# Spun products of constants ahead of TensorE's four resumptions, in a two-layer gated attention kernel

## The chip, the cores and the metric

One NeuronCore of one Trainium2 chip. The metric is the time of one execution on the device in microseconds (us), the median over several. TensorE (PE) multiplies matrices into PSUM, whose eight banks hold 128 x 512 fp32 each; VectorE (DVE), ScalarE (ACT) and GpSimd (POOL) work beside it, and SyncE (SP) issues most DMAs. PE's clock stands at one of two levels, 1.2 or 2.4 GHz; the profile shows it as granted clock 0.50 or 1.00.

## What is computed

Four residual sublayers on x of 4 x 512 tokens with 512 features, everything fp32:

```python
x = x + tanh(g_xattn[0]) * L0_xattn(layernorm(x), itok, ctx, ctx, ctx)     # each token's expert: silu(x C) * (x C), then C again
x = x + tanh(g_ffn[0])   * L0_ffn(layernorm(x), ...)                       # top 2 of 8 experts, 512 -> 352 -> 512, silu
x = x + tanh(g_xattn[1]) * L1_xattn(layernorm(x), ctx, ctx, gamma)         # attention in heads over the feature axis
x = x + tanh(g_ffn[1])   * L1_ffn(layernorm(x), ...)                       # dense 512 x 512 plus rank 8 adapters, top 2 of 8
```

In the first sublayer the expert of a token is given by its token id (4 experts, whose three weight matrices are the same slice of the context). In the second a router's scores choose two of eight experts and their softmax gives the gates.

## The kernel before

One program for each engine, written by hand, each with its own order and its own waits on semaphores; nothing is moved by a planner. PE executes its instructions in the order of its block (lines 1329 to 1664), so a wait holds up everything behind it. Tokens go in tiles of 128 rows. A product of full precision is made of three fp32r products of high and low parts (`three`, line 1336); a tile is transposed by four PE transposes of 128 x 128 (`transpose4`, line 1331). The stages, in PE's order:

- Routing of layer 1: the counts (line 1364) and a table of tokens by expert (`table`, line 1367), from which DVE makes the gather's list `tab1`. POOL gathers the token tiles (line 523), DVE takes their statistics (line 954, semaphore `stats_ready`) and normalises them (line 957, `xn_ready`).
- Layer 1: `xT1` transposes tile 0, then `step1` runs over 19 tiles and one more. Each step transposes the activation of the tile before, multiplies this tile by its expert (`product1`, twelve matmuls of 512 columns), transposes the next and multiplies the one before again. ACT copies the transposed tile's high part (line 675), DVE subtracts for the low part (line 1024). Ahead of `step1` PE waits for the context's low parts, `c_lo`, made by POOL and DVE (line 377).
- Router of layer 2: POOL scatters every finished tile to DRAM (line 547, semaphores `scattered`). When all are there SP loads the normalised rows back in four loads (line 429, `n_here`); PE transposes 16 tiles (`nT_of`, in banks 0, 1, 5, 6), scores them (`score`, line 1425) and turns the scores back (`score_back`, line 1433). Then DVE chooses the experts, and PE makes the counts (line 1450) and the second table (line 1457), which gives the gather lists of layer 2 (semaphore `tab_psum`).
- Layer 2: `xT2` transposes the first gathered tile, `step2` runs over 39 tiles in the same manner, with twelve products of 352 columns and six of 512 each; ACT and DVE and POOL split the weights into high and low parts (lines 737, 743, 584, 1115, 1120). Its rows y go to DRAM.
- Attention: POOL gathers the y rows (line 600; the first lands on `y_here[0][0]`), DVE adds them (line 1169), POOL makes the scale, ACT the query `xq` (line 788). PE scores (`score`, line 1519, banks 0 to 3), DVE takes the maximum (line 1187), ACT the exponential (line 800), PE transposes the probabilities (line 1533) and multiplies by the values (line 1550).
- The last sublayer, in part beside the attention's end.

Bank 1 is used by the counts of layer 1, by the router's transposes and by the attention's scores, and at no other time. `ones_b` and `before` are bf16 constants of 128 x 128 (all ones, and ones above the diagonal) which POOL makes at the start (lines 501, 503).

Of the kernel before, what the change touches and what calls it, by code (L numbers as in the profile page):

```python
# [28 lines left out]
P = 128  # L29
B, S, D = 4, 512, 512  # L30
TT = B * S // P
KT = D // P
# [4 lines left out]
NT1 = TT + E1 - 1  # L37
# [63 lines left out]
def program(nc, x, tok, ctx, ctxT, small, gw, w1T, b1, w2T, wall, bw, out):  # L101
    outer = ExitStack()
    with outer:
        def sb(stack, name, shape, dt=F32):
            return stack.enter_context(nc.sbuf_tensor(name, shape, dt))

        def sem(name):
            return outer.enter_context(nc.semaphore(name))

        bank = [outer.enter_context(nc.psum_tensor(f"bank{i}", [P, 512], F32)) for i in range(8)]  # L110
# [9 lines left out]
        ones_b = sb(outer, "ones_b", [P, P], BF16)  # L120
        before = sb(outer, "before", [P, P], BF16)
# [171 lines left out]
        stats_seen, stats_ready, rstd_ready = map(sem, ("stats_seen", "stats_ready", "rstd_ready"))  # L293
# [5 lines left out]
        scattered = [sem(f"scattered{i}") for i in range(2)]  # L299
# [3 lines left out]
        y_here = [[sem(f"y_here{t}_{c}") for c in range(2)] for t in range(PLAIN)]  # L303
# [30 lines left out]
        def buf(tensor, b, n=D):  # L334
            return tensor[:, b * n:(b + 1) * n]
# [51 lines left out]
        def expert2(eng, i):  # L387

            return eng.value_load(texp2[0:1, bass.ds(i, 1)], min_val=0, max_val=E2 - 1)  # L389
# [4 lines left out]
        def second_weights(e, i):  # L394
            return w2[:, bass.ds(e * (HT * D) + i * D, D)]
# [934 lines left out]
        def _(pe):  # L1330
            def transpose4(dst, src):
                for i in range(KT):
                    ins = pe.transpose(dst[:, i * P:(i + 1) * P], src[:, i * P:(i + 1) * P], ident[:, :])  # L1333
                return ins

            def three(pairs, dst, start=True, stop=True):

                n = 0
                for a_hi, a_lo, b_hi, b_lo in pairs:
                    for a, b in ((a_hi, b_hi), (a_hi, b_lo), (a_lo, b_hi)):  # L1340
                        n += 1
                        ins = pe.matmul(dst, a, b, start=start and n == 1, stop=stop and n == 3 * len(pairs))  # L1342
                return ins
# [10 lines left out]
            def table(dst, part, ids, first, last, n):  # L1354

                w = ids.shape[1] // n
                for i in range(first, last):
                    ins = pe.matmul(dst, part[:, i * P:(i + 1) * P], ids[:, i * w:(i + 1) * w], start=i == 0, stop=i == n - 1)
                return ins
# [5 lines left out]
            pe.wait_ge(ids_ready, 1)  # L1365
            pe.wait_ge(sel_ready, 1)
            table(bank[2][:, 0:W1], part1[:, :], id1[:, :], 0, TT, TT).then_inc(tab_psum, 1)


            def xT1(t):  # L1370
                pe.wait_ge(L1.xn_ready, t.i + 1)
                transpose4(bank[3], xn).then_inc(L1.xT_psum, 1)

            def expert1(i):
                e = pe.value_load(texp1[0:1, bass.ds(i, 1)], min_val=0, max_val=E1 - 1)
                return [w[:, bass.ds(e * (KT * S), KT * S)].rearrange("p (j k n) -> p k j n", j=KT, k=KT) for w in (c_hi, c_lo)]

            def product1(hi, lo, weights, dst):
                w_h, w_l = weights
                return three([(hi[:, i * P:(i + 1) * P], lo[:, i * P:(i + 1) * P], w_h[:, i], w_l[:, i])  # L1380
                              for i in range(KT)], dst)

            def step1(k, c, last=2):
                t, p = tile(k, c), tile(k, c - 1)
                if c >= 1:
                    pe.wait_ge(L1.a_ready, p.i + 1)
                    transpose4(bank[5], act).then_inc(L1.aT_psum, 1)
                if last >= 1:
                    w = expert1(t.i)
                    pe.wait_ge(L1.xT_ready, t.i + 1)  # L1390
                    product1(xT_hi, xT_lo, w, bank[4][:, :]).then_inc(L1.p_ready, 1)
                if last >= 2:
                    xT1(tile(k, c + 1))
                if c >= 1:
                    w = expert1(p.i)
                    pe.wait_ge(L1.aT_ready, p.i + 1)
                    if p.i >= 2:
                        pe.wait_ge(x1_done, p.i - 1)
                    product1(aT_hi, aT_lo, w, bank[6 + p.b][:, :]).then_inc(L1.y_ready, 1)
# [3 lines left out]
            pe.wait_ge(c_lo_done, E1 - 1)  # L1403
            for c in range(NT1 + 1):
                step1(0, c, min(2, NT1 - c))


            def nT_of(t):
# [42 lines left out]
            for c in range(4):  # L1451
# [4 lines left out]
                n = 2 * TT  # L1456
                ins = table(bank[7][:, 0:3 * W2], part2[:, :], id2[:, :], c * n // 4, (c + 1) * n // 4, n)
            ins.then_inc(tab_psum, 1)


            def xT2(t):
                pe.wait_ge(L2.gathered[t.b], 16 * (t.r + 1))
                transpose4(bank[3], buf(xg, t.b)).then_inc(L2.xT_psum, 1)

            def step2(k, c, last=2):
                t, p = tile(k, c), tile(k, c - 1)
                if c >= 1:
                    pe.wait_ge(L2.a_ready, p.i + 1)
                    for i in range(HT - 1):
                        pe.transpose(bank[5][:, i * P:(i + 1) * P], act[:, i * P:(i + 1) * P], ident[:, :])  # L1470
                    pe.transpose(bank[7][0:HL, 0:P], act[:, (HT - 1) * P:H2], ident[:, :]).then_inc(L2.aT_psum, 1)
                if last >= 1:
                    pe.wait_ge(L2.xT_ready, t.i + 1)
                    for i in range(KT):
                        if i < KT - 1:
                            pe.wait_ge(w1_lo_pool, 3 * t.i + i + 1)
                        else:
                            pe.wait_ge(w1_lo_done, t.i + 1)
                        x_hi, x_lo = (z[:, i * P:(i + 1) * P] for z in (x2T_hi, x2T_lo))
                        w_h, w_l = (buf(z, i, H2) for z in (w1_hi, w1_lo))  # L1480
                        three([(x_hi, x_lo, w_h, w_l)], bank[4][:, 0:H2], i == 0, i == KT - 1).then_inc(w1_used, 1)
                if last >= 2:
                    xT2(tile(k, c + 1))
                if c >= 1:
                    pe.wait_ge(L2.aT_ready, p.i + 1)
                    if c >= 3:
                        pe.wait_ge(L2.y_copied, p.i)
                    y = bank[6 * (1 - p.b)]
                    for i in range(HT - 1):
                        pe.wait_ge(w2_lo_done, (HT - 1) * p.i + i + 1)  # L1490
                        h_hi, h_lo = (buf(z, i, P) for z in (hT_hi, hT_lo))
                        three([(h_hi, h_lo, buf(w2_hi, i), buf(w2_lo, i))], y[:, :], i == 0, False).then_inc(w2_used, 1)
                    n = HL + 1
                    e = expert2(pe, p.i)
                    pe.wait_ge(hT_last_ready, p.i + 1)
                    pe.matmul(y[:, :], hT_last[0:n, :], second_weights(e, HT - 1)[0:n], start=False, stop=True).then_inc(w2_used, 1)  # L1496
# [10 lines left out]
            step2(0, NT2 - 2)  # L1507
            step2(0, NT2 - 1, 1)
            step2(0, NT2, 0)


            def score(k, u):
# [193 lines left out]
```

## Time and profile before

| | us |
|---|---|
| median of 3 runs | 722.46 |
| lowest, highest | 721.67, 723.29 |
| the profiled execution | 720.81 |
| its span, first to last instruction | 719.1 |
| PE busy in the span | 619.8 (86%) |
| DVE, ACT, POOL busy | 519.6, 409.9, 351.1 |
| mean granted clock of PE | 0.948 |

The profile is of one execution. A matmul's busy time includes the drain of its result, so two that follow each other overlap; what one costs in a row of many is the distance of their starts. In the rows, names are those of the program with buffer numbers left out; most products of PE have the line of the helper that records them (1333 or 1342). The chain of waits follows the work that ended last back from the end of the span, at each step to what released it.

### The profile page before, as it was taken

Reading aid. Unit: us, or ns where it says so; the run is one execution under the profiler, and the core shown is the slowest. Engines: PE = TensorE matmul, PEld = TensorE weight load, DVE = VectorE, ACT = ScalarE, POOL = GpSimd, SP = SyncE. Lnnn points to the kernel's source line nnn. Section 1 sums busy time; section 2 is a strip of 40 time slices with the busy share of each in tenths; the row PEclk is TensorE's granted clock in tenths of the full one; section 3 lists DMA queues with packets and bytes.
Section 4 is the critical chain, followed back from the end, with each engine's and each line's share of the span. In section 5 each row is a group of like instructions: output and inputs, shape, how many; then the busy total and the mean of one; then the engine's idle time right before and its main releaser. Section 6 shows DMA issues by size and latency. Waiting matters only on the chain.

```text
span 719.1 us, 16333 instructions
## 1 busy us (share of the span) xinstructions
PE 619.8 (86%) x4815; PEld 476.7 (66%) x4816; DVE 519.6 (72%) x995; ACT 409.9 (57%) x861; POOL 351.1 (49%) x453
## 2 busy tenths in 40 slices
PE   2399999965449999999999955999999999869997
PEld 2288888844347877787877832667766766647775
DVE  8667777642666888888888857788788887665643
ACT  5123333322256878778787834788887878642310
POOL 4636665440076777767777626366455421231200
PEclk9999999996758999999999995999999999999999
DMA  6324565528813323333232236354454521000112
GB/s 235 103 94 168 178 246 185 204 107 326 337 54 117 117 88 107 98 101 103 88 117 88 94 118 138 78 105 90 100 92 93 107 44 45 2 0 30 59 59 88
DMA packets 32358, 82.75 MB, mean 115 GB/s; under 512 B 4477, under 2 KB 4477, under 8 KB 31550
## 3 DMA queue, kind: packets, MB, share of 16 engines
q1 hardware_dynamic: 20718, 50.26, 19.8%
q0 software_dynamic: 11600, 31.99, 17.6%
q8 instruction: 21, 0.34, 0.2%
q14 instruction: 19, 0.16, 0.1%
HBM read 59.43 MB, written 24.38 MB: 117 GB/s over the span
## 4 chain that ended last, share of the span: by engine, by line
PE 67%; DVE 13%; issue 7%; ACT 5%; DMA 3%; POOL 2%; DVEq 2%; ACTq 1%; SPq 0%; POOLq 0%
PE bank L1342 34%; PE bank L1550 7%; PE bank L1519 7%; PE bank L1533 6%; PE bank L1333 5%; PE bank L1496 3%; PE bank L1563 2%; ACT w_hi L743 2%; DVE w_lo L1120 2%; POOL id L385 1%; DVEq L389 1%; ACT act L762 1%; DVE hT_lo L1133 1%; DVE st L952 1%; DVE pT L1194 1%
## 5 line engine op out<-in xcount | busy, mean ns | idle before, releaser
L584 POOL TENSOR_TENSOR w_lo<-w,w_hi 128x352 fp32r<-128x352 f32 x117 | 107.5, 946 | 49.9 <-ACT w_hi L737 49.8
L800 ACT ACTIVATE prob<-bank,negm 128x512 f32<-128x512 f32 x128 | 87.0, 688 | 34.3 <-DVE negm L1187 32.0
L1187 DVE TENSOR_REDUCE negm<-bank 128x1 f32<-128x512 f32 x128 | 81.8, 681 | 7.0 <-PE bank L1519 5.9
L1519 PE MATMUL bank<-kraw,xq 64*128 64x512 f32 x256 | 73.7, 649 | 13.3 <-ACT xq L788 13.3
L737 ACT ACTIVATE w_hi<-w 128x704 fp32r x78 | 61.8, 793 | 34.6 <-PE bank L1342 28.6
L518 POOL TENSOR_SCALAR ve<-mv 128x1 f32<-128x1 f32 x51 | 11.3, 221 | 136.2 <-DVE mv L1182 74.9
L1550 PEld LDWEIGHTS bank<-pT,vraw 128*64 128x64 f32 x1024 | 57.0, 138 | 12.2 <-issue 12.1
L1194 DVE COPY pT<-bank 128x512 f32<-128x512 f32 x64 | 43.9, 686 | 28.9 <-PE bank L1533 28.9
L1550 PE MATMUL bank<-pT,vraw 128*64 128x128 f32 x1024 | 63.0, 277 | 0.0
L1533 PEld LDWEIGHTS bank<-ident,prob 64*128 64x128 f32 x1024 | 38.6, 141 | 36.7 <-issue 36.7
L1342 PE MATMUL bank<-w_hi,x2T_hi 128*128 128x352 f32 x156 | 54.4, 348 | 1.4 <-DVE x2T_lo L1109 1.4
L1120 DVE TENSOR_TENSOR w_lo<-w,w_hi 128x512 fp32r<-128x512 f32 x78 | 50.8, 689 | 1.3 <-ACT w_hi L743 1.3
L1342 PE MATMUL bank<-w_hi,x2T_lo 128*128 128x352 f32 x156 | 51.0, 327 | 0.0
L1342 PE MATMUL bank<-w_lo,x2T_hi 128*128 128x352 f32 x156 | 50.8, 326 | 0.0
L1533 PE MATMUL bank<-ident,prob 64*128 64x64 f32 x1024 | 46.3, 230 | 4.7 <-DVE pT L1194 2.0
L1115 DVE TENSOR_TENSOR w_lo<-w,w_hi 128x352 fp32r<-128x352 f32 x39 | 45.9, 1177 | 3.1 <-ACT w_hi L737 3.1
L743 ACT ACTIVATE w_hi<-w 128x512 fp32r x78 | 46.7, 624 | 2.0 <-PE bank L1342 0.3
L523 POOL DMA_INDIRECT xg<-xx_dram,tab x39 | 42.0, 1077 | 10.5 <-DVE grow L1104 4.8
L566 POOL DMA_INDIRECT xs<-y_dram,row x26 | 41.6, 1599 | 7.3 <-issue 5.7
L1109 DVE TENSOR_TENSOR x2T_lo<-bank,x2T_hi 128x512 fp32r<-128x512 f32 x39 | 27.0, 692 | 23.5 <-ACT x2T_hi L747 23.5
L1333 PE MATMUL bank<-ident,xn 128*128 128x128 f32 x140 | 21.5, 298 | 24.9 <-DMA xn<-xx_dram 12.6
L808 ACT ACTIVATE pT<-bank 128x512 f32<-128x512 f32 x64 | 38.3, 598 | 6.6 <-PE bank L1533 6.0
(234 smaller groups left out, 1661.3 us busy)
## 6 DMA issues: line engine op xcount, KB each, us to landing
y_dram<-ysb SPq DMA_DIRECT2D x39, 256.0 KB, 2.1
w<-w1T_in SPq DMA_DIRECT2D x8, 704.0 KB, 4.2
craw<-ctxT_in SPq DMA_DIRECT2D x4, 1024.0 KB, 8.1
xn<-xx_dram SPq DMA_DIRECT2D x4, 1024.0 KB, 8.4
xs<-xx_dram SPq DMA_DIRECT2D x4, 1024.0 KB, 8.4
kraw<-ctx_in SPq DMA_DIRECT2D x16, 256.0 KB, 2.7
vraw<-ctxT_in SPq DMA_DIRECT2D x16, 256.0 KB, 2.7
out<-res SPq DMA_DIRECT2D x16, 256.0 KB, 2.0
```

The source lines that it names most:

```text
L584: pool.tensor_tensor(buf(w1_lo, i, H2), first_weights(e, i), f32(buf(w1_hi, i, H2)), ALU.subtract).then_inc(w1_lo_pool, 1)
L737: sc.activation(w1_hi[:, i * H2:(i + 2) * H2], first_weights(e, i, 2), copy).then_inc(w1_hi_done, 1)
L743: sc.activation(buf(w2_hi, i), second_weights(e, i), copy).then_inc(w2_hi_done, 1)
L800: sc.activation(prob[:, j * S:(j + 1) * S], score_bank(u, r), ACT.Exp, bias=negm[:, j:j + 1], accum_out=esum[:, i:i + 1]).then_inc(s_exp, 1)
L1120: v.tensor_tensor(buf(w2_lo, i), second_weights(e, i), f32(buf(w2_hi, i)), ALU.subtract).then_inc(w2_lo_done, 1)
L1187: v.tensor_reduce(negm[:, m % RING:m % RING + 1], score_bank(u, r), X, ALU.max, negate=True).then_inc(s_max, 1)
L1194: v.tensor_copy(pT_half(u, 1), bank[5][:, :]).then_inc(pT_ready[1], 1)
L1333: ins = pe.transpose(dst[:, i * P:(i + 1) * P], src[:, i * P:(i + 1) * P], ident[:, :])
L1342: ins = pe.matmul(dst, a, b, start=start and n == 1, stop=stop and n == 3 * len(pairs))
L1519: pe.matmul(score_bank(u, r), xq[head(r), t.b * D + i * P:t.b * D + (i + 1) * P], kraw[head(r), t.b * D:(t.b + 1) * D], start=True, stop=T ...
L1533: ins = pe.transpose(bank[4 + h][:, (r * KT + i) * DH:(r * KT + i + 1) * DH], prob[head(h), p:p + P], ident[head(h), head(h)])
L1550: ins = pe.matmul(bank[6 + t.b][head(r), q * P:(q + 1) * P], vraw[:, v:v + DH], pT_of(u, r, i), start=i == 0, stop=i == KT - 1)
```

## The change

A helper `spin(n)` in PE's program issues n matmuls of the constant `before` with `ones_b`, read four times over as 512 columns, into bank 1; nobody reads the result. It is called at four places: after the table of layer 1, behind a wait for the first tile's statistics (10 matmuls); after the last product of layer 1, behind waits for all scatters (12); after the table of layer 2 (10); and after layer 2, behind a wait for the first gathered y rows (11). The rest of the program is as it was.

```diff
+            def spin(n):
+
+                many = ones_b[:, :].unsqueeze(1).to_broadcast([P, KT, P])
+                for _ in range(n):
+                    pe.matmul(bank[1][:, :], before[:, :], many, start=True, stop=True)
+
             def three(pairs, dst, start=True, stop=True):
...
             table(bank[2][:, 0:W1], part1[:, :], id1[:, :], 0, TT, TT).then_inc(tab_psum, 1)
+            pe.wait_ge(stats_ready, 1)
+            spin(10)
...
                 step1(0, c, min(2, NT1 - c))
+            pe.wait_ge(scattered[0], 16 * ((NT1 + 1) // 2))
+            pe.wait_ge(scattered[1], 16 * (NT1 // 2))
+            spin(12)
...
             ins.then_inc(tab_psum, 1)
+            spin(10)
...
             step2(0, NT2, 0)
+            pe.wait_ge(y_here[0][0], 16)
+            spin(11)
```

## Rows read from the trace of the kernel before

**Rows 1.** The page's slices: busy tenths and granted clock, 40 slices of the span.

```profile
PE   2399999965449999999999955999999999869997
...
PEclk9999999996758999999999995999999999999999
```

**Rows 2.** The chain of waits: start us, us, what (engine, tile, line, count).

```profile
26.55 2.20 DVE c_lo L377
...
29.86 4.66 PE bank L1342 x12
...
36.70 3.02 PE bank L1342 x12
...
179.74 1.80 PE bank L1333 x16
...
215.73 3.90 PE bank L1342 x12
...
222.09 2.00 PE bank L1342 x12
...
437.53 2.06 PE bank L1519 x3
...
454.85 0.91 PE bank L1519 x4
```

**Rows 3.** Timeline around point 1: start, us, engine, line, out<-in, count, idle before.

```profile
22.59 0.18 DVE L954 BATCH_NORM_AGGREGATE mv<-st 128x2 f32<-128x6 f32 x1
...
26.60 1.12 PE L1333 MATMUL bank<-ident,xn 128*128 128x128 f32 x4 [12.27 <-DVE xn L957]
...
27.82 0.60 ACT L675 ACTIVATE xT_hi<-bank 128x512 fp32r<-128x512 f32 x1 [11.06 <-PE bank L1333]
...
30.88 0.63 PE L1342 MATMUL bank<-c_hi,xT_lo 128*128 x1
...
31.30 0.63 PE L1342 MATMUL bank<-c_hi,xT_hi 128*128 x1
```

**Rows 4.** Timeline at point 2, PE's first work after layer 1.

```profile
169.17 5.70 PE L1333 MATMUL bank<-ident,xn 128*128 128x128 f32 x32 [12.62 <-DMA xn<-xx_dram]
```

**Rows 5.** Timeline ahead of point 3: PE's count, table and first gathered tile.

```profile
191.00 1.03 PE L1351 MATMUL bank<-marks,ones_b 128*128 128x120 bf16 x15
...
205.01 3.67 PE L1358 MATMUL bank<-id,part 128*128 128x120 f32 x16 [0.73 <-POOL id L385]
...
213.23 1.09 PE L1333 MATMUL bank<-ident,xg 128*128 128x128 f32 x4 [4.55 <-DMA xg<-xx_dram,tab]
```

**Rows 6.** Windows: stretch, length, busy us (count) by engine, granted clock, DMA.

```profile
169.20:173.20 4.00, 4.00 (x19) 4.00 (x20) 1.04 (x2) 1.19 (x2) 0.00 (x0) 0.50 1.05 390
173.40:177.00 3.60, 3.60 (x33) 2.59 (x32) 1.60 (x4) 2.00 (x4) 0.00 (x0) 1.00 1.10 416
215.80:221.00 5.20, 4.67 (x16) 4.20 (x16) 0.53 (x1) 2.05 (x3) 2.40 (x4) 0.50 0.76 243
...
437.50:446.30 8.80, 8.16 (x46) 4.21 (x48) 4.71 (x8) 4.79 (x13) 6.16 (x8) 0.50 0.75 178
446.40:449.70 3.30, 1.27 (x22) 0.68 (x20) 3.23 (x6) 1.40 (x4) 0.72 (x1) 1.00 0.67 102
449.80:453.10 3.30, 3.30 (x20) 1.80 (x20) 2.17 (x5) 3.30 (x9) 1.99 (x4) 0.50 0.17 64
...
646.20:647.70 1.50, 0.00 (x0) 0.00 (x0) 0.69 (x1) 0.77 (x2) 1.31 (x4) 1.00 0.00 0
647.80:651.10 3.30, 3.30 (x8) 1.93 (x9) 0.00 (x0) 0.00 (x0) 0.77 (x1) 0.50 0.00 0
```

**Rows 7.** The tile xn: SP's loads of it (first and last start), and their landing.

```profile
L429 SPq DMA_DIRECT2D xn<-xx_dram x4: 382/508/931, 164.0 to 165.5; - x4
...
DMA to landing us min/median/max: 5.1/8.4/13.2
```

**Rows 8.** Timeline ahead of point 4: DVE's first addition of gathered y rows.

```profile
432.25 0.68 DVE L1169 TENSOR_TENSOR xs<-xs,yt 128x512 f32<-128x512 f32 x1
```

## The prediction

> **What bounds the kernel now.** I read the slices of the page first [rows 1]: TensorE (PE) is busy nine tenths or more in most of them, and the granted clock is full except in three places, in slices 9 to 12, counted from 0, of 18 us each (162 to 234 us), in slice 24 (431 to 449 us) and, too short to show there, near 648 us [rows 6]. Then the chain of waits [rows 2]: from 29.86 us to the end of layer 1 it runs over PE products, 3.02 us for the second twelve matmuls, after 4.66 for the first. A change is therefore worth something where PE itself stands last in the chain and runs at half clock. Where PE stands still for a load or for another engine, it can be given work for nothing, as long as that work ends before the wait does.
>
> The four points of the change are PE's resumptions after its longest waits: 26.60 us after 12.3 us idle [rows 3], 169.17 after 12.6 [rows 4], 213.23 after 4.6 [rows 5], and 437.53, in slices 23 and 24, where the page has PE half busy [rows 1, 2]. At three of them the clock rows show 0.50 (the 1.2 GHz level) when PE resumes: 0.50 from 169.2 to 173.2 with PE busy throughout, 1.00 (2.4 GHz) from 173.4; 0.50 from 215.8 to 221.0; 0.50 from 437.5 to 446.3 [rows 6]. At the first point the record has no entry and reads 1.00, but the starts of the products lie 0.42 us apart [rows 3], against 0.25 a little later (3.02 us by twelve) [rows 2]. So it too starts at half clock.
>
> **What is added.** 43 products of two constants, 512 columns each, in four groups (10, 12, 10, 11). Nothing is removed, moved or read differently; no DMA is added, and SP's, POOL's, ACT's and DVE's queues are as before. Two costs are to be settled: how long a group lasts, and what waits behind it in PE's queue.
>
> Price of one spun product: before shows no bf16 product with 512 columns. Lower neighbour: the fp32r product of 512 columns at half clock, 0.42 us from start to start [rows 3]. Upper neighbour: the fifteen bf16 products of the count, 1.03 us for 120+112+...+8 = 960 columns, 1.07 ns a column, so 0.55 us for 512 [rows 5]; these are short, each pays its own weight load. I take 0.42, the row with the same number of columns, and half of it once the clock is up. Groups then last at most 4.2, 5.0, 4.2 and 4.6 us.
>
> Point 1: the wait added is for the first tile's statistics, done at 22.59+0.18 = 22.77 us [rows 3]; the transposes behind it need the normalised tile, which is made later from the same statistics, so the wait itself holds nothing up. 22.77+4.2 = 27.0 us against 26.60 when the transposes could start: 0.4 us late. What hides it: DVE is at the subtraction c_lo until 26.55+2.20 = 28.75 us [rows 2] and takes the transposed tile only then; the transposes ended at 27.72 and ACT's copy, begun at 27.82, at 28.42 [rows 3]. Slack 0.3 us; if that cover were gone, 0.4 us at most. I take 0.1 lost.
> Point 2: PE waits for the same scatters as SP, whose loads go out at 164.0 us [rows 7]; 164.0+5.0 = 169.0 against 169.17, when the first load is in [rows 4]. Cost nothing.
> Point 3: the table products end at 205.01+3.67 = 208.68; +4.2 = 212.9 against 213.23, when the gathered tile is in [rows 5]. Cost nothing.
> Point 4: the wait is for the first gathered y rows. DVE, which waits for the same, added them at 432.25 [rows 8], so they were in by then; 432.25+4.6 = 436.9 at the latest, against 437.53 [rows 2]. Cost nothing.
>
> **What is gained, if the clock is up when the real work starts and stays up.**
> Point 1: the first twelve products take 4.66 us, the second twelve 3.02 [rows 2]: 1.6 us. Behind it the chain is PE through layer 1, so the gain passes on.
> Point 2: 32 transposes take 5.70 us [rows 4]; sixteen take 1.80 at full clock [rows 2], so 2.1 us could go. But the fourth load is late next: issued by 165.5, landing 13.2 us later [rows 7], 178.7 us. Its transposes began at 179.74 in the chain [rows 2]; 0.9 us is all that can be won, and behind it the chain runs through the scores to DVE unchanged.
> Point 3: 3.90 us against 2.00 for twelve products [rows 2], and four transposes of 1.09 us [rows 5] at about half: 1.9+0.5 = 2.4 us. Late next are ACT's w_hi and act, which follow the products and shift with them.
> Point 4: the first scores hold DVE's maximum up by 2.06 us; four score instructions take 0.91 at full clock [rows 2], so about 1.0 us. After that ACT and DVE take turns with PE and the start-up is theirs as much as PE's.
> Ceiling: 1.6+0.9+2.4+1.0 = 5.9 us.
>
> **What stays of it.** Two rows speak of keeping the clock. It rose at 446.4 and was back at 0.50 by 449.8, after 3.3 us in which PE was busy for 1.27. And it read 1.00 from 646.2 to 647.7 with PE idle, then 0.50 from 647.8 on, just when twelve products resumed [rows 6]. So a pause of 1.5 us, or a sparse stretch, can be enough, and the added group doesn't reach all the way to the dense work: at point 1 there are four transposes and then 29.86-27.72 = 2.1 us of nothing; at point 3 four transposes and then 215.73-214.32 = 1.4 us; at point 4 at least 437.53-436.9 = 0.6 us, more if the rows come sooner, then scores in bursts. Only at point 2 does dense work follow at once. How long after the resumption the clock rises also differs: 4.1 us at 169.2, 5.3 at 215.7, 8.9 at 437.5 [rows 2, 6]. A group of 4 to 5 us may thus see the rise at its middle or at its end. I take: point 2 nearly all, 0.8 (between 0.2 and 0.9); point 3 three fifths, 1.5 (0 to 2.4); point 1 less than half, 0.7, minus the 0.1 lost (-0.1 to 1.6); point 4 0.3 (0 to 1.0). Sum 0.6+0.8+1.5+0.3 = 3.2 us. The three middle values are choices between the ends, made by the length of the pause.
>
> What the Trainium skill says here speaks against a part of it: its page "TensorE: Matmul & The Clock Gate", Part 4 (PE-mode transpose), has the full clock not engage for transposes, which don't count as a busy PE in the same way. The trace doesn't agree: from 169.20 to 173.20 PE did nothing but transposes, and at 173.40 the clock was 1.00. I go by the row; what the rule would make of the time is the third rival.
>
> The profiled execution took 720.81 us (span 719.1), 1.65 below the median 722.46 of the runs shown, and its sum would be 717.6; against the median it is 722.46-3.2 = 719.3 us, the forecast.
>
> **Rivals.**
> 1. The clock is held across every pause. For: PE works through most of each pause's neighbourhood. Against: the fall after 1.5 us of idling. Ceiling 5.9 us: 716.6 us.
> 2. The clock is lost in the pauses at points 1, 3 and 4, and only point 2 pays, less the late transposes: 0.8-0.1 = 0.7 us, 721.8 us. For: the two falls in [rows 6]. Against: at point 3 the pause is short and the tables run up to the group.
> 3. Transposes neither raise nor hold the clock. Then it falls within point 2's transposes (perhaps 0.4 us won), and at points 1 and 3 the gap is the transposes and the pause together, 2.8 us: lost. 722.1 us. Against: the rise at 173.4. This is what the page named above comes to.
> 4. Slower: the groups overrun. If a spun product takes 0.55 us and the clock stays down meanwhile, the groups last 5.5, 6.6, 5.5 and 6.1 us: point 1 ends at 28.3, 1.7 late, 0.3 of it hidden; point 3 at 214.2, 1.0 late; point 2 at 170.6, hidden behind the fourth load; point 4 at the latest at 438.4, up to 0.9 late. With nothing won, 1.4+1.0 = 2.4 to 3.3 us more: about 725 us. It decides from 0.38 us a product at point 1 (3.8 us by ten), 0.43 at point 2, 0.45 at point 3. Against: 0.42 in the row of the same width.
> 5. It does nothing: constants in an unread bank don't raise the clock. Then only the 0.1 lost: 722.6 us. No row of before speaks for that.
>
> **How the numbers follow.** Forecast 719.3 with its own spread 717.5 to 721.0: 0.60. Rival 1: 0.15. Rival 2: 0.13. Rival 3: 0.03. Rival 4: 0.06. Rival 5: 0.03. A measurement of this kernel can tell about 0.2%, 1.4 us, from no change. Forecast and rival 1 are beyond that, 0.75; rivals 2, 3 and 5 within, 0.19; rival 4 slower, 0.06. The range takes in the ceiling and rival 2, with some of the runs' own spread of 0.8 us on either side: 716.3 to 722.1.
>
> **What would show each step.** In the profile of the changed kernel the four groups stand as 10, 12, 10 and 11 matmuls of bf16; their start-to-start times, 0.42 and then half of it, show the price and the moment of the rise. The first transposes should start no later than 27.0 and 213.3. At point 1 the first twelve products should fall from 4.66 towards 3.0; at point 2 the 32 transposes from 5.70 towards 4, and the last sixteen should start with their load near 178.7 minus what layer 1 gained; at point 3 the twelve from 3.90 towards 2.0. If the clock reads 0.50 or the spacing 0.42 again once dense work begins, rival 2 holds there. Wrong would make it above all the pauses: each is settled by a clock that I can't see for the changed order of work, and a later start-up of the attention loop could shift its own falls either way.

## The result, and the profile after

| | before | after |
|---|---|---|
| median, 20 runs each, us | 722.77 | 717.28 |
| ratio (95% interval) | | 0.9941 (0.9924 to 0.9958) |
| profiled execution, us | 720.81 | 715.91 |
| its span, us | 719.1 | 714.1 |
| mean granted clock | 0.948 | 0.962 |

One of the 20 executions of before took 844.52 us, counts as slow and is left out of the ratio. The ratio is 4.3 us won (3.0 to 5.5); the forecast said 3.2. It isn't the quotient of the two medians, which lie 5.5 us apart; here and below, "won" is what the ratio makes of the median of before. The executions spread more than the other 19 of before (719.9 to 724.8): 712.7 to 723.4 us, and within the kernel the quick ones have the higher mean clock (712.73 us at 0.964, 723.41 at 0.933).

The page's slices of the changed kernel, against [rows 1]: the second slice has PE at 5 for 3, where the first group stands; the dip of the clock at slices 9 to 12 is a slice shorter, and slice 24 is at 8 for 5.

```profile
PE   2599999957568999999999955999999999769997
...
PEclk9999999997659999999999998999999999999999
```

The chain of waits of the changed kernel, against [rows 2] (PE's helper for products has moved to line 1348, for the scores to 1533):

```profile
22.92 4.45 PE bank L1340 x10
...
29.89 3.04 PE bank L1348 x12
...
35.13 3.02 PE bank L1348 x12
...
162.26 8.51 DMA xn<-xx_dram
170.82 2.87 PE bank L1333 x16
...
215.34 3.30 PE bank L1348 x12
...
221.10 1.98 PE bank L1348 x12
...
436.43 1.11 PE bank L1533 x3
```

Layer 1's first twelve products take 3.04 us instead of 4.66, layer 2's 3.30 instead of 3.90, and the first scores 1.11 instead of 2.06. At the router the chain has a new piece: a load of xn, waited for until 170.82, where PE's transposes stood at 169.17 before.

The timeline of PE at the four points, against [rows 3 to 5]:

```profile
22.92 4.45 PE L1340 MATMUL bank<-ones_b,before 128*128 128x512 bf16 x10 [8.55 <-DVE mv L954]
27.16 1.06 PE L1333 MATMUL bank<-ident,xn 128*128 128x128 f32 x4
...
161.87 4.24 PE L1340 MATMUL bank<-ones_b,before 128*128 128x512 bf16 x12 [7.45 <-DMA xx_dram<-xs,put]
166.99 1.94 PE L1333 MATMUL bank<-ident,xn 128*128 128x128 f32 x16 [0.88 <-DMA xn<-xx_dram]
170.82 2.87 PE L1333 MATMUL bank<-ident,xn 128*128 128x128 f32 x16 [1.89 <-DMA xn<-xx_dram]
...
208.54 4.37 PE L1340 MATMUL bank<-ones_b,before 128*128 128x512 bf16 x10
213.29 0.63 PE L1333 MATMUL bank<-ident,xg 128*128 128x128 f32 x4 [0.38 <-DMA xg<-xx_dram,tab]
...
430.03 4.76 PE L1340 MATMUL bank<-ones_b,before 128*128 128x512 bf16 x11 [6.94 <-DMA yt<-y_dram,row]
436.43 1.99 PE L1533 MATMUL bank<-kraw,xq 64*128 64x512 f32 x8 [1.65 <-ACT xq L788]
```

The groups last as costed: ten products from 22.92 to the next start at 27.16 is 0.42 us each. What stands behind groups 2 to 4 (transposes, and at point 4 the scores) still waits for its inputs (0.88, 0.38, 1.65 us), so nothing was held up there; at point 1 the transposes began 0.56 us later than before and the products at 29.89 instead of 29.86.

The clock in the stretches that answer to [rows 6]:

```profile
164.90:168.90 4.00, 3.12 (x22) 2.09 (x20) 0.69 (x1) 0.97 (x2) 0.00 (x0) 1.00 1.00 348
168.90:170.80 1.90, 0.03 (x1) 0.00 (x0) 0.69 (x1) 0.22 (x1) 0.00 (x0) 1.00 1.05 402
171.80:175.10 3.30, 3.30 (x18) 1.69 (x15) 1.38 (x2) 0.91 (x2) 0.00 (x0) 0.50 1.16 443
...
212.70:216.00 3.30, 1.51 (x9) 1.08 (x9) 1.34 (x2) 0.60 (x1) 3.15 (x4) 1.00 0.40 88
216.20:219.40 3.20, 3.20 (x13) 2.81 (x11) 0.52 (x1) 1.44 (x2) 1.47 (x3) 0.50 0.94 326
...
434.60:436.40 1.80, 0.18 (x1) 0.00 (x1) 1.57 (x3) 0.81 (x1) 1.53 (x3) 1.00 0.13 18
436.50:446.00 9.50, 5.47 (x57) 2.66 (x59) 7.60 (x13) 5.88 (x15) 6.89 (x8) 1.00 0.75 184
```

At the router the clock was up for the first sixteen transposes, PE then stood 1.9 us waiting for the second load, and from 171.7, 0.9 us after it had gone on, the clock was at 0.50. At layer 2 it was up for the transposes and four of the twelve products, then down again. At the attention it rose before the scores and stayed.

To see where the 5.0 us of span went I cut the kernels into stages at fixed instructions, from the starts in each timeline: layer 1 from the first tile's statistics (line 954) to its last residual (1014), router from SP's first load (429) to DVE's first scores (1068), layer 2's head from there to its first y copy (1125), its body to the query (788), the rest to the end. The experiments below are in the same table.

| kernel (groups) | layer 1 | router | layer 2 head | body | attention and last |
|---|---|---|---|---|---|
| before | 134.0 | 22.6 | 40.8 | 209.2 | 282.5 |
| after (1, 2, 3, 4) | 131.8 | 24.8 | 39.7 | 209.1 | 278.7 |
| e1 (1) | 131.8 | 22.9 | 40.9 | 209.2 | 282.5 |
| e2 (2) | 134.2 | 22.1 | 42.5 | 209.2 | 281.8 |
| e3 (3) | 133.6 | 22.4 | 38.7 | 209.5 | 280.9 |
| e4 (4) | 133.4 | 22.9 | 41.0 | 209.2 | 279.5 |
| e5 (1, 2, 3) | 134.4 | 21.5 | 38.7 | 210.4 | 280.1 |
| e6 (waits only) | 133.3 | 23.0 | 40.9 | 209.2 | 282.4 |
| e7 (4 with 18) | 133.2 | 22.9 | 40.8 | 209.5 | 278.7 |
| e8 (1, 3 bridged) | 131.8 | 22.3 | 38.9 | 209.5 | 280.5 |
| e9 (all, 1 and 3 bridged, 4 with 18) | 131.6 | 21.5 | 38.8 | 210.0 | 278.5 |
| e10 (e9 without 2) | 131.8 | 23.0 | 38.8 | 209.6 | 279.9 |
| e11 (all doubled) | 134.0 | 22.7 | 40.2 | 209.6 | 283.0 |
| e12 (1 bridged) | 132.1 | 23.3 | 42.6 | 209.8 | 281.0 |

In the pair before and after: -2.2, +2.2, -1.1, -0.1, -3.8. The forecast's own terms were 0.6, 0.8, 1.5 and 0.3. So in this one execution the router lost what layer 1 had won, and the attention's start won most. How far one execution goes can be read from the cells without a group of their own: layer 1 takes 133.2 to 134.2 us there, the router 22.3 to 23.3, layer 2's head 40.8 to 42.6, the last stage 280.1 to 282.5. Nor are the profiled executions typical: those of e3 and e9 are the fastest of their kernels, that of e2 is among its slowest. The experiments ask which of this is the rule and which the one execution.

### The profile page after: what moved, and what is told of

Its sections match the earlier page's. It is cut to its first block, busy times and chain, and to the rows that moved or that the text cites. A ratio compares the mean times of both kernels' runs of the same rounds, so it can differ in the third digit from the quotient of the medians.

```text
span 714.1 us, 16420 instructions
## 1 busy us (share of the span) xinstructions
PE 628.9 (88%) x4858; PEld 476.8 (67%) x4859; DVE 519.6 (73%) x995; ACT 409.5 (57%) x861; POOL 351.5 (49%) x453
## 4 chain that ended last, share of the span: by engine, by line
PE 66%; DVE 13%; issue 7%; ACT 6%; DMA 3%; POOL 2%; DVEq 2%; ACTq 1%; SPq 0%; POOLq 0%
PE bank L1348 34%; PE bank L1564 7%; PE bank L1533 7%; PE bank L1547 5%; PE bank L1333 4%; PE bank L1508 3%; PE bank L1577 2%; ACT w_hi L743 2%; DVE w_lo L1120 2%; DMA xn<-xx_dram 1%; POOL id L385 1%; DVEq L389 1%; ACT act L762 1%; DVE st L952 1%; DVE hT_lo L1133 1%
## 5 line engine op out<-in xcount | busy, mean ns | idle before, releaser
L1533 PE MATMUL bank<-kraw,xq 64*128 64x512 f32 x256 | 69.7, 617 | 1.6 <-ACT xq L788 1.6
L1348 PE MATMUL bank<-w_hi,hT_hi 128*128 128x512 f32 x78 | 34.4, 441 | 6.6 <-DVE hT_lo L1133 6.3
```

The source lines that it names most:

```text
L1533: pe.matmul(score_bank(u, r), xq[head(r), t.b * D + i * P:t.b * D + (i + 1) * P], kraw[head(r), t.b * D:(t.b + 1) * D], start=True, stop=T ...
```

## The experiments

My theory after the two profiles was that the fourth group carries the change and the second gives nothing; its rival was the forecast's list of terms.

**e1, e2, e3, e4: one group alone.** Each keeps one call of `spin` with its waits and leaves out the other three, as here e1:

```diff
...
-            pe.wait_ge(scattered[0], 16 * ((NT1 + 1) // 2))
-            pe.wait_ge(scattered[1], 16 * (NT1 // 2))
-            spin(12)
...
             ins.then_inc(tab_psum, 1)
-            spin(10)
...
-            pe.wait_ge(y_here[0][0], 16)
-            spin(11)
```

> Only the group ahead of layer 1 (10 products) stays. Theory from the two profiles: when the clock stays up across the pause, the first twelve products take 3.0 instead of 4.7 us and layer 1 ends 1.6 to 2.1 us earlier; when it is lost, nothing. Mean gain about 1 us. Rival, the forecast's own term: 0.6 us. Rival, clock held always: 1.6 us.

> Only the group ahead of the router (12 products) stays. Theory: the sixteen first transposes run at full clock, then PE waits for the second load (1.9 us in the profile of the change), and the stage ends with the loads whatever PE does: gain 0, between -0.8 and 0.8 us. Rival, the forecast's own term: 0.8 us faster. Rival, the group does harm because the clock falls in the wait for the second load: 1 to 2 us slower.

> Only the group ahead of layer 2 (10 products) stays. Theory: the clock is up for the first transposes (0.63 instead of 1.09 us) and for a part of the first twelve products (3.3 instead of 3.9 us): 1.2 us gained, between 0.2 and 2.4 by the moment of the rise. The forecast's own term, 1.5 us, can't be told from this.

> Only the group ahead of the attention (11 products) stays. Theory: this is the largest part: the first scores take 1.1 instead of 2.1 us, and where the clock then stays up the whole start-up of the attention loop is shorter, 3 to 4 us gained; where it is lost in the pause before the scores, nothing. Mean 2 to 3 us. Rival, the forecast's own term: 0.3 us, at most 1.0.

| | median, us | ratio to before (721.54) | won, us |
|---|---|---|---|
| e1 | 720.25 | 0.9980 (0.9966 to 0.9994) | 1.4 (0.4 to 2.5) |
| e2 | 720.79 | 0.9975 (0.9957 to 0.9993) | 1.8 (0.5 to 3.1) |
| e3 | 720.26 | 0.9983 (0.9965 to 1.0001) | 1.2 (-0.1 to 2.5) |
| e4 | 722.32 | 1.0001 (0.9979 to 1.0023) | -0.1 (-1.7 to 1.5) |

The theory from one pair of profiles falls: over twelve executions each, groups 1 and 2 pay, group 3 as much by its middle value, though its interval just takes in nothing, and the fourth pays nothing on the whole. The 2 to 3 us expected of it lie outside its interval, though e4's own profiled execution was at 279.5 us in the last column, 3.0 better than before. Its runs spread widely: 716.9 and 717.5 us at mean clocks of 0.957 and 0.955, but 723.76, 724.21 and 725.22 us at 0.947. The fourth group wins several us in some executions and nothing in others. Group 2's 1.8 us is the least sure of the three: the medians lie 0.75 us apart, and the router of e2's profiled execution is 0.5 us shorter than before.

**e5: without the fourth.**

```diff
-            pe.wait_ge(y_here[0][0], 16)
-            spin(11)
```

> Groups 1 to 3 stay, the one ahead of the attention is left out. If the single groups add up (1.4, 1.8 and 1.2 us in their medians and ratios, the fourth nothing), this is as fast as the change, a ratio of 0.994 to the kernel before, about 4.4 us. Rival, from the two profiles of before and after, where the attention's start-up won 3.9 us: only about 1 us is left, 0.998 to 0.999.

716.50 us, ratio 0.9926 (0.9901 to 0.9952), 5.3 us won (3.5 to 7.2). The first expectation holds: groups 1 to 3 give all that the change gives. Its profiled execution also shows the loss that the prediction feared at point 1. PE's timeline, and the windows around the first products (granted clock third from the right):

```profile
22.70 3.66 PE L1340 MATMUL bank<-ones_b,before 128*128 128x512 bf16 x10 [8.40 <-DVE mv L954]
26.55 0.66 PE L1333 MATMUL bank<-ident,xn 128*128 128x128 f32 x4 [0.19 <-DVE xn L957]
29.81 0.79 PE L1348 MATMUL bank<-c_hi,xT_hi 128*128 x1 [2.60 <-DVE xT_lo L1024]
...
25.50:28.70 3.20, 1.52 (x8) 0.62 (x6) 3.05 (x5) 1.37 (x2) 2.94 (x3) 1.00 0.54 170
28.90:35.60 6.70, 5.79 (x15) 4.52 (x16) 2.07 (x7) 0.58 (x2) 3.26 (x5) 0.50 0.29 81
```

and its chain of waits:

```profile
29.81 5.50 PE bank L1348 x12
...
37.48 3.02 PE bank L1348 x12
```

The 1.00 in the first window proves nothing, as the record reads 1.00 from the start, at half clock too; but ten products in 3.66 us instead of 4.45, and transposes in 0.66 instead of 1.06, show that the clock rose within the group. Four transposes and a pause of 2.6 us followed, and the twelve products ran wholly at half clock, 5.50 us, longer than without any group [rows 2]. Layer 1 took 134.4 us, where every other kernel with a group 1 of ten products took 131.6 to 132.1.

**e6: the waits without the products.**

```diff
-                for _ in range(n):
+                for _ in range(0):
```

> The added waits stay, all 43 products are left out. Theory: it is the products and the clock they raise; the waits hold nothing up: ratio 1.000, within 0.7 us. Rival, the waits or the shifted instruction stream do part of it: over 1 us either way.

721.27 us against 722.45, ratio 0.9997 (0.9979 to 1.0014). It is the products; the waits give 1.5 us at the most, by the interval, and every stage of e6 stands within 0.7 us of before.

**e7: a longer fourth group alone.**

```diff
-            spin(11)
+            spin(18)
```

> Only the group ahead of the attention, with 18 products instead of 11, so that it reaches to about 436 us, where the scores begin. Theory: the eleven lose the clock in the pause ahead of the scores in most executions; the longer group keeps it, and 2 to 4 us are gained against the kernel before. Rival: the clock is lost in the attention's own sparse start, whatever stands ahead of it: no gain, or 0.5 us lost where the group overruns the scores' start.

718.34 us, ratio 0.9958 (0.9938 to 0.9978), 3.0 us won (1.6 to 4.5), where eleven products won nothing. The timelines at the scores, first e4 with eleven, then e7 with eighteen:

```profile
430.70 4.88 PE L1340 MATMUL bank<-ones_b,before 128*128 128x512 bf16 x11 [6.68 <-DMA yt<-y_dram,row]
437.29 1.99 PE L1527 MATMUL bank<-kraw,xq 64*128 64x512 f32 x8 [1.71 <-ACT xq L788]
```

```profile
430.77 6.45 PE L1340 MATMUL bank<-ones_b,before 128*128 128x512 bf16 x18 [6.95 <-DMA yt<-y_dram,row]
437.30 1.99 PE L1527 MATMUL bank<-kraw,xq 64*128 64x512 f32 x8
```

Seven products more, and the scores start at the same time: at full clock they fit into the 1.71 us of pause. The clock around the end of e4's group:

```profile
430.70:435.80 5.10, 4.88 (x11) 1.50 (x11) 4.44 (x7) 1.55 (x3) 3.03 (x3) 0.50 0.44 139
436.00:437.20 1.20, 0.00 (x0) 0.00 (x0) 1.01 (x3) 0.81 (x1) 1.03 (x2) 1.00 0.17 19
```

And the stretch after the start-up, first e4's, then e7's:

```profile
446.30:449.50 3.20, 2.94 (x22) 1.47 (x24) 1.98 (x6) 2.56 (x6) 1.32 (x3) 0.50 0.88 173
```

```profile
446.30:449.50 3.20, 2.93 (x46) 2.21 (x48) 3.18 (x7) 2.56 (x6) 1.48 (x4) 1.00 0.82 166
```

In e4 the clock was at half there, and PE got through 22 matmuls in it against 46. That eighteen products win where eleven don't is shown by the ratios. Why isn't: both profiled executions had the clock up at the scores, and no trace shows an execution in which eleven products gave nothing. The theory, that they lose the clock in the pause, is one reading. Another fits as well: in e4 the group ended at 435.58 us and the clock rose only after 435.8, so in other executions the eleven may end before it rises at all. No run tells the two apart. Nor does the longer group always hold the clock: in e10, with eighteen products, it was at 0.50 again by 444 us, in a wait of 2.41 us within the loop's start-up, as in e4 at 446.3; e7 has the same wait and kept the clock.

**e8: groups 1 and 3, bridged.** Four more products behind the first transposes of each layer:

```diff
             xT1(tile(0, 0))
+            spin(4)
...
             xT2(tile(0, 0))
+            spin(4)
...
-            pe.wait_ge(scattered[0], 16 * ((NT1 + 1) // 2))
-            pe.wait_ge(scattered[1], 16 * (NT1 // 2))
-            spin(12)
...
-            pe.wait_ge(y_here[0][0], 16)
-            spin(11)
```

> Groups 1 and 3 only, with four more spun products each behind the first transposes, in the pause before the dense products (2.1 us at layer 1, 1.4 us at layer 2). Theory: the clock is lost in these pauses in part of the executions; bridged, both groups pay nearly their ceiling, 1.6 and 2.4 us: 3.5 to 4.0 us against the kernel before, where the two alone gave 1.4 + 1.2 = 2.6. Rival: the pauses lose nothing: 2.6 us as without, or less, where the four products at half clock (1.7 us) hold the dense products up by 0.3 us.

714.84 us, ratio 0.9909 (0.9882 to 0.9935), 6.6 us won (4.7 to 8.5). The four products in each pause pay: the two groups alone had given 2.6 by their middle values. PE in e8 around the two pauses:

```profile
26.97 0.60 PE L1333 MATMUL bank<-ident,xn 128*128 128x128 f32 x4
27.41 1.03 PE L1340 MATMUL bank<-ones_b,before 128*128 128x512 bf16 x4
29.80 0.49 PE L1348 MATMUL bank<-c_hi,xT_hi 128*128 x1 [1.36 <-DVE xT_lo L1024]
...
211.37 1.03 PE L1340 MATMUL bank<-ones_b,before 128*128 128x512 bf16 x4
212.94 0.43 PE L1348 MATMUL bank<-w_hi,x2T_hi 128*128 128x352 f32 x1 [0.55 <-DVE x2T_lo L1109]
213.21 0.32 PE L1348 MATMUL bank<-w_lo,x2T_hi 128*128 128x352 f32 x1
```

The four products cost nothing, as PE waits 1.36 and 0.55 us after them, and the products of both layers start at full clock. At layer 1 the traces bear the theory out, as far as four executions can: in e8, e10 and e12 the transposes had run at full clock (0.60 to 0.61 us) as in e5 (0.66), and the products kept it. At layer 2 they don't tell: without the bridge e3 and e5 kept the clock too (head of 38.7 us in both). That e8 wins more than the 3.5 to 4.0 us expected isn't wholly explained: in the table 2.2 us of its profiled execution lie in layer 1 and 1.9 in layer 2's head, but 2.0 in the attention, which has no group in e8. e3, e5 and e12 show 1.5 to 2.4 us there too. In before the start-up runs at 0.50 for 8.8 us from the first score [rows 6], in e8 from the first score at 433.37 to 436.4, 3.0 us:

```profile
432.50:436.40 3.90, 3.03 (x8) 1.27 (x8) 1.60 (x4) 0.95 (x2) 3.14 (x6) 0.50 0.78 247
436.60:443.20 6.60, 3.52 (x42) 1.66 (x40) 5.85 (x10) 5.47 (x15) 4.59 (x3) 1.00 0.66 98
```

The clock's rise falls at another place of the start-up. An earlier arrival of the attention doesn't explain it: its query is 4.2 us earlier than before in e8, but 1.4 us later in e12, and 1.8 us earlier in e1, which won nothing there. Whether it is a rule for this kernel or the profiled executions' luck stays open.

**e12: group 1 alone, bridged.** e1 with `spin(4)` behind `xT1(tile(0, 0))`.

> Group 1 alone with its four more products behind the first transposes. Theory: the pause of 2.1 us loses the clock in part of the executions; bridged, the ceiling of 1.6 to 2.1 us is paid in all of them: 2 us against the kernel before, where the group alone gave 1.4, and a narrow spread. Rival: it is the pause of layer 2 alone that matters: 1.4 us as without.

719.67 us against 721.88, ratio 0.9968 (0.9949 to 0.9987), 2.3 us (0.9 to 3.7). The middle value is the theory's, but its interval takes in e1's 1.4, and the runs (717.7 to 722.7) are no narrower; e12 alone can't tell the two.

**e9, e10: everything bridged, with and without group 2.** e9 is the change with both `spin(4)` and `spin(18)`; e10 leaves out group 2.

> All four groups, with four more products each behind the first transposes of the two layers and 18 ahead of the attention. Theory: the parts add up, 6.6 us for the two bridged groups, 3.0 for the longer fourth and up to 1.8 for the second: 9 to 11 us against the kernel before, ratio 0.985 to 0.988, faster than the change by 5 us and more. Rival: the parts overlap, since each run's gain hangs on the same clock, and no more than the 6.6 us of the two bridged groups is won.

> The same without the group ahead of the router. Theory, from that group alone (1.8 us, interval 0.5 to 3.1): 1 to 2 us slower than with it. Rival, from the profile of the change, where the loads set that stage's end: the same time as with it, within 0.7 us.

e9: 714.19 us, ratio 0.9902 (0.9877 to 0.9927), 7.1 us won (5.3 to 8.9). e10: 715.14 us, 0.9913 (0.9887 to 0.9939). The parts don't add up to 9 to 11 us: the rival holds, and the bridged layers carry nearly all. e9 is faster than the change (0.9941; the two intervals just touch) and the best of all, though e8 and e10 lie within its interval. Whether group 2 is worth its 1 us beside the others isn't settled by these medians; in the profiled executions the router took 21.5 us with it and 23.0 without.

**e11: double counts, for the prediction's fourth rival.** 20, 24, 20 and 22 products.

> The four groups of the change at double length (20, 24, 20, 22 products). Theory: once the clock is up a product takes 0.22 us, so groups 1 and 3 last about 6 us and end 2.3 and 1.2 us after their inputs are there, about 1 us of each behind nothing; what is won by the clock outweighs it, since the longer group leaves a shorter pause: 2 to 5 us against the kernel before. Rival, the fourth of the prediction: overrun groups make the kernel slower than before, by 2 us and more.

719.70 us, ratio 0.9973 (0.9954 to 0.9991), 1.9 us won (0.6 to 3.3), at the low end of the theory; the rival's sign was wrong, its mechanism is there. PE at layer 1 in e11:

```profile
23.02 7.18 PE L1340 MATMUL bank<-ones_b,before 128*128 128x512 bf16 x20 [8.71 <-DVE mv L954]
30.04 0.60 PE L1333 MATMUL bank<-ident,xn 128*128 128x128 f32 x4
32.20 0.49 PE L1348 MATMUL bank<-c_hi,xT_hi 128*128 x1 [1.57 <-DVE xT_lo L1024]
```

The dense products begin 2.3 us later than at 29.86 [rows 2], and layer 1 ends as late as without a group (134.0 us). What the clock won the overrun took back. e11 has a mean clock of 0.963 in its profiled execution, as high as the change's 0.962, and by the ratios it is some 2 us slower: a clock that is up while PE spins counts in that mean and buys nothing.

## Why the prediction came out as it did

**The sum.** 3.2 us forecast, 4.3 measured (3.0 to 5.5), faster with the chance that stood highest. By the single groups it is made of 1.4 + 1.8 + 1.2 - 0.1 = 4.3 us, against the forecast's 0.6 + 0.8 + 1.5 + 0.3; that they add up to the tenth is luck, as each has an interval of 1 us and more to either side. Every one of the four forecast terms lies in the interval of its run, so the medians alone refute none of them. The profiles do refute two of the steps behind them.

**The price of a spun product** and what waits behind the groups: right. 0.42 us at half clock (4.24 us for the ten of point 1), 1.03 us for the last four of e8 at full clock, the drain included; the waits cost nothing (e6) and the groups held up only point 1's transposes, by 0.56 us instead of 0.4, and DVE's c_lo still covered it (products at 29.89 against 29.86).

**Point 1**: right in kind, undersized. Of the three profiled executions with an unbridged group of ten, after and e1 reached the ceiling of 1.6 us and e5 lost it, in the pause that the prediction named. I gave it less than half. What sets them apart is the moment of the rise: in after and e1 the transposes behind the group still took 1.06 us, so the clock rose only behind them or at their end, and the pause was 1.7 us; in e5 it rose within the group, the transposes were done sooner, and the pause was 2.6.

**Point 2**: the step that failed is "only at point 2 does dense work follow at once". Sixteen transposes follow at once; at full clock they are through at 168.9 and PE waits 1.9 us for the second load, where before it was slow enough never to wait. In the profile of after the clock fell 0.9 us behind that wait and the stage took 2.2 us more than before. In e2, e5 and e9 the clock stayed, and the stage took 21.5 to 22.1 us instead of 22.3 to 23.3 without the group. PE at the router, first in after what follows the transposes of the second load (begun at 170.82), then e9, where the same wait is 0.68 us:

```profile
173.62 1.79 PE L1436 MATMUL bank<-xs,gwp 128*32 128x512 f32 x8
175.33 1.97 PE L1333 MATMUL bank<-ident,xn 128*128 128x128 f32 x16
```

```profile
166.97 1.94 PE L1333 MATMUL bank<-ident,xn 128*128 128x128 f32 x16 [1.07 <-DMA xn<-xx_dram]
169.59 1.97 PE L1333 MATMUL bank<-ident,xn 128*128 128x128 f32 x16 [0.68 <-DMA xn<-xx_dram]
171.49 1.06 PE L1437 MATMUL bank<-xs,gwp 128*32 128x512 f32 x8
172.49 1.97 PE L1333 MATMUL bank<-ident,xn 128*128 128x128 f32 x16
```

I had looked for the load that is late next and named the fourth; it was the second, and it cost both itself and the clock. SP issued the first load at 161.8 us in either kernel; the second was there 9.0 us later in after and 7.8 in e9, and the transposes and first scores behind it took 4.5 us against 2.9. So of the 3.3 us by which the router of after is longer than e9's, 1.2 are that load and 1.6 the half clock behind it; the last 0.5 lie in the last scores turned back, where the clock fell once more.

**Point 3**: right in kind and size, as far as the interval of e3 goes. 1.2 us measured for 1.5. In after the clock was back at 0.50 within the first twelve products, behind the pause of 1.4 us: 3.30 us for 2.00 at best. In e3 and e5 it held through the same pause and the head was 2.1 us shorter than before, so the loss comes in some executions only. The late next (ACT's w_hi and act) shifted with the products as said.

**Point 4**: right in the median, wrong in the step. I put the ceiling at 1.0 us, the first scores alone, with ACT and DVE setting the pace after them. With the clock held (e7) 3.0 us are won, and 3.8 in the pair of profiles: the whole start-up of the loop gets shorter, transposes of the probabilities and products with the values included (22 matmuls against 46 in the stretch above). With eleven products the median is nothing, which the 0.3 happened to meet: luck. Whether they lose the clock in the pause ahead of the scores, as the second rival has it, or end before it rises isn't shown.

**The rivals.** The first, a clock held across every pause, put the ceiling at 716.6 us; e8, with points 1 and 3 alone, won 6.6 us (4.7 to 8.5) where those two were to give 4.0 at most, so the ceiling was too low; it left out the attention, where 2.0 us of e8's profiled execution lie. The second fits point 4 in the median, holds in part of the executions at points 1 and 3 (e5, after), and not as a whole. The third, transposes that neither raise nor hold the clock: not so. In e11 32 transposes follow the second group, and this is the window that holds them:

```profile
171.50:175.00 3.50, 3.50 (x33) 3.38 (x31) 2.08 (x3) 2.07 (x4) 0.00 (x0) 1.00 1.05 388
```

But for the end of the last spun product PE did nothing but transposes, and the clock stayed at 1.00 for these 3.5 us. The Trainium skill's page "TensorE: Matmul & The Clock Gate", Part 4 (PE-mode transpose), has the full clock not engage for them; these fp32 transposes disagree with it, here as in [rows 6]. The fourth, overrun, needs double counts, and then eats the gain without turning it (e11). The fifth is out: e6 beside the rest shows that products of constants into an unread bank do raise the clock.

## What to carry to other kernels

An idle matrix engine can be kept at its full clock with products nobody reads, if they fit into a wait that is there anyway; look for the pauses between the last spun product and the dense work, since the clock can be lost there (e5), and put a few products into those too (e8 against e1 and e3; a longer group, e7 against e4). Count them by the time at which the input lands and at both clock levels: too few can win nothing (e4), too many hold up the work (e11), and a mean clock that rises with the spinning proves nothing. And don't size such a change from one profiled execution: here one pair of profiles ranked the four points almost the wrong way round.

## What the runs showed of the hardware that I had not expected

- A faster PE can lose its clock where a slower one kept busy: at the router of after it stood 1.9 us for a load that it had not waited for in before, and 0.9 us after it had gone on the clock fell to 0.50: 2.87 us for sixteen transposes that take 1.94 at full clock. The clock can also fall without a pause: in the same stage PE is recorded as busy throughout from 173.6 to 186.6 us, and the clock, at 1.00 from 175.2, was at 0.50 again from 185.5.
- The clock fell behind a pause of 1.9 us at the router of after, and between four transposes and the products at point 1 of e5 (2.6 us idle); after 1.66 us at point 1 of after (27.16+1.06 to 29.89) and 1.65 us ahead of its scores it was up, but in both places it had risen no sooner than with the last spun product. Through the 1.4 us at layer 2 it held in e3 and not in after. So the length of a pause alone doesn't settle it.
- Twelve runs of one kernel spread by 8 us with the clock (e4, 716.9 at 0.957 to 725.2 at 0.947), where before spread by 5 (719.8 to 724.9).
